# Loading x alone, a PSUM bank as scaling input, and earlier sums at the end of the softmax layers of a graph network

## The diff under test

Setup: the loads of indices, vectors and weights start once the fourth fifth of x is there; the maxima of x's rows come after the scales; ScalarE copies the first six transposed blocks; TensorE takes the small transposes of the checks at block 8 and not at block 4.

Softmax layers: at the step of the last pair, ScalarE copies the sums of the pair before ahead of the last exponential, TensorE turns two pairs, and VectorE adds up, divides and places three pairs ahead of the last product.

Nodes stages of the first two layers: ScalarE issues the stores of chunks 21 and 23, and the stores of SyncE are written out and no loop. Feeding stage: the activation goes to the other half of PSUM bank 4, the scaling reads it there and writes SBUF, and the next matmul into that bank waits for the scaling.

```diff
--- before.py
+++ after.py
@@ -368,6 +368,7 @@
             PART = TILES // 5
             STEP = 4
             STEPS = -(-TILES // STEP)
+            FIRST = 6
             hrow = [work[0:TILE, b, 0:STEP * D].rearrange("p (k d) -> p k d", k=STEP) for b in range(4)]
             table = msg_table.rearrange("(c p k) d -> p c (k d)", p=TILE, k=2)
 
@@ -375,6 +376,7 @@
                 return range(i * STEP, min((i + 1) * STEP, TILES))
 
             def sync(e, S):
+                e.wait_ge(S("x3"), 32)
                 e.dma_start(dst_i, a["dst_cols"].rearrange("p (g j) -> p g j", j=J)).then_inc(S("indices"), 16)
                 for h in range(2):
                     e.dma_start(row_i[h].bitcast(I32), a["dst_rows"][h * GT:(h + 1) * GT, :]).then_inc(S("indices"), 16)
@@ -399,13 +401,14 @@
 
             def dve(e, S):
                 for k in range(5):
-                    at = slice(k * PART, (k + 1) * PART)
                     e.wait_ge(S(f"x{k}"), 32)
-                    e.tensor_reduce(xmax[0:TILE, at], x_rows[:, at, :], AX, ALU.max).then_inc(S("xmax"), 1)
                     for t in range(k * PART, (k + 1) * PART):
                         e.bn_stats(rstat[:, t, :], x_rows[:, t, :]).then_inc(S("stats"), 1)
                 e.wait_ge(S("stats"), TILES)
                 row_scales(e, S)
+                for k in range(5):
+                    at = slice(k * PART, (k + 1) * PART)
+                    e.tensor_reduce(xmax[0:TILE, at], x_rows[:, at, :], AX, ALU.max).then_inc(S("xmax"), 1)
                 e.wait_ge(S("xmax"), 5)
                 e.tensor_tensor(xmax[0:TILE, :], xmax[0:TILE, :], sc[0:TILE, :], ALU.mult).then_inc(S("xmax"), 1)
                 e.wait_ge(S("xmax"), 6)
@@ -416,7 +419,7 @@
                 e.tensor_reduce(small[0:TILE, 11:12], xmax[0:TILE, :], AX, ALU.max).then_inc(S("max_col"), 1)
                 setup_dve(e, S)
                 shift_rest(e, S)
-                for i in range(STEPS):
+                for i in range(FIRST, STEPS):
                     n = len(tiles(i)) * TILE
                     e.wait_ge(S("turn"), i + 1)
                     e.tensor_copy(in_order(xT[:, i * STEP * TILE:i * STEP * TILE + n]), by_node(ps[4 + i % 4][:, 0:n])).then_inc(S("xT"), 1)
@@ -434,23 +437,30 @@
                         ins = e.activation(hrow[i % 4][:, k, :], x_rows[:, t, :], ACT.Relu, bias=sh[0:TILE, t:t + 1],
                                            scale=sc[0:TILE, t:t + 1])
                     ins.then_inc(S("h"), 1)
+                    k = i - 1
+                    if 0 <= k < FIRST:
+                        n = STEP * TILE
+                        e.wait_ge(S("turn"), k + 1)
+                        e.activation(in_order(xT[:, k * n:(k + 1) * n]), by_node(ps[4 + k % 4][:, 0:n]), ACT.Copy).then_inc(S("xT_first"), 1)
 
             def pe(e, S):
                 e.wait_ge(S("const"), 6)
                 for i in range(STEPS):
-                    if i == 4:
+                    if i == 8:
                         e.wait_ge(S("worst"), 1)
                         e.transpose(ps[0][0:1, 0:P], small[:, 8:9], ident[:, :]).then_inc(S("worst_row"), 1)
                         shift_pe(e, S)
                     e.wait_ge(S("h"), i + 1)
-                    if i >= 4:
-                        e.wait_ge(S("xT"), i - 3)
+                    if 4 <= i < FIRST + 4:
+                        e.wait_ge(S("xT_first"), i - 3)
+                    if i >= FIRST + 4:
+                        e.wait_ge(S("xT"), i - 3 - FIRST)
                     for k in range(len(tiles(i))):
                         ins = e.transpose(ps[4 + i % 4][:, k * TILE:(k + 1) * TILE], hrow[i % 4][:, k, :], ident[0:TILE, 0:TILE])
                     ins.then_inc(S("turn"), 1)
 
             names = ("zeros indices starts src weights vecs row_f rel relw rel_out const worst worst_row v x0 x1 x2 x3 x4 xmax "
-...
@@ -837,7 +847,14 @@
                     s = 2 * (i.off % SLOTS) + h
                     wait(e, S(f"gather{layer}_{s}"), i, 16, 64 - 16 * (i.off % SLOTS))
 
+                def copy_sums(k):
+                    wait(e, S("sums"), k)
+                    wait(e, S("turned"), k - 2)
+                    e.activation(by_node[k.off % 2], ps[k.off % 2][0:WW, 0:wide], ACT.Copy).then_inc(S("by_node"), 1)
+
                 def step(i):
+                    if i.base is None and i.off == LASTPAIR:
+                        copy_sums(i - 1)
                     if i.inside(NPAIR):
                         b = i.off % SLOTS
                         parts = halves(i)
@@ -857,11 +874,8 @@
                             if g == 0:
                                 wait(e, S(f"term_out{k.off % 2}"), k, 8, -8 * (k.off % 2))
                             e.activation(term_out[k.off % 2][:, g, :], ps[4 + g][:, :], ACT.Copy).then_inc(S("term"), 1)
-                    if (i - 1).inside(NPAIR):
-                        k = i - 1
-                        wait(e, S("sums"), k)
-                        wait(e, S("turned"), k - 2)
-                        e.activation(by_node[k.off % 2], ps[k.off % 2][0:WW, 0:wide], ACT.Copy).then_inc(S("by_node"), 1)
+                    if (i - 1).inside(NPAIR) and not (i.base is None and i.off == LASTPAIR):
+                        copy_sums(i - 1)
                     c = chunk(i, 3)
                     if c is not None:
                         wait(e, S("W1"), c, 1, SLOTS)
@@ -908,8 +922,9 @@
                             for t in range(2):
                                 ins = few0_of(e, ps[4 + g], t, er[k.off % SLOTS][:, g * J:(g + 1) * J, :])
                             ins.then_inc(S("few_e0"), 1)
-                    if (i - 2).inside(NPAIR):
-                        k = i - 2
+                    for k in [i - 2, i - 1] if i.base is None and i.off == LASTPAIR else [i - 2]:
+                        if not k.inside(NPAIR) or i.base is None and i.off == NPAIR:
+                            continue
                         wait(e, S("by_node"), k)
                         wait(e, S("agg0" if attr else "acc"), k - 2)
                         to, rows = turned(k)[0], by_node[k.off % 2]
@@ -953,11 +968,48 @@
                     e.tensor_scalar(er[k.off % SLOTS], bank[:, :].rearrange("p (j c) -> p j c", c=HALF), 0.0, None,
                                     ALU.max).then_inc(S("er"), 1)
 
+                at_node = {}
+
+                def add_up(k):
+                    b = k.off % SLOTS
+                    by = e.value_load(shifts[0:1, bass.ds(k.times(1), 1)], min_val=0, max_val=WW)
+                    wait(e, S("turned"), k)
+                    new = turned(k)[1].rearrange("p (k w) -> p k w", k=2)
+                    ins = e.tensor_tensor(sums[b][:, :, 0:WW], sums[b - 1][:, :, bass.ds(by, WW)], new, ALU.add)
+                    ins.then_inc(S("acc"), 1)
+                    w = at_node["w"] = e.value_load(starts[0:1, bass.ds(k.times(2), 1)], min_val=0, max_val=N - 1)
+                    if attr:
+                        wait(e, S("agg0"), k - 1)
+                        to = Z0[0:HALF, bass.ds(w, WW)]
+                        e.tensor_tensor(to, to, turned(k)[0][2][0:HALF], ALU.add).then_inc(S("agg0"), 1)
+                    wait(e, S("acc"), k)
+                    e.reciprocal(aggr[b], sums[b][:, 0, 0:WW]).then_inc(S("over"), 1)
+
+                def divide(k):
+                    b = k.off % SLOTS
+                    wait(e, S("over"), k)
+                    e.tensor_tensor(aggr[b], aggr[b], sums[b][:, 1, 0:WW], ALU.mult).then_inc(S("quot"), 1)
+                    if k.base is None and k.off == 0:
+                        e.wait_ge(S("kept"), 1)
+
+                def place(k):
+                    w = at_node["w"]
+                    wait(e, S("quot"), k)
+                    wait(e, S("node"), k - 1)
+                    e.tensor_tensor(acc[:, 0, bass.ds(w, WW)], aggr[k.off % SLOTS], xT_all[:, bass.ds(w, WW)],
+                                    ALU.add).then_inc(S("node"), 1)
+
                 def step(i):
                     if i.base is None and i.off == 0:
                         onehot_of(i)
                         if attr:
                             first_layer(i)
+                    last = i.base is None and i.off in (LASTPAIR, NPAIR + 1, NPAIR + 2)
+                    if i.base is None and i.off == LASTPAIR:
+                        for k in range(LASTPAIR - late, LASTPAIR):
+                            add_up(At(None, k))
+                            divide(At(None, k))
+                            place(At(None, k))
                     if i.inside(NPAIR):
                         b = i.off % SLOTS
                         parts = halves(i)
@@ -966,32 +1018,19 @@
                             m = pair_rows[:, b, lo:hi, 0:D]
                             e.scalar_tensor_tensor(out=m, in0=m, scalar=EPS_MSG, in1=pair_rows[:, b, lo:hi, D:2 * D], op0=ALU.add,
                                                    op1=ALU.mult).then_inc(S("mexp"), 2 // len(parts))
```

(54 more changed lines are left out.)

## What the kernel has to compute

```python
h = relu(layernorm(x))
for i in range(3):                       # first block: three softmax layers
    msg = relu(h[src]) + 1e-7
    out = softmax_aggregate(msg, dst, n) + h
    t = out @ W1[i] + b1[i]
    t = relu(batchnorm(t) * gamma[i] + beta[i])
    h = relu(t @ W2[i] + b2[i])
x = x + h
h = relu(layernorm(x)); e = edge_attr    # second block: three edge layers
for nw, ew, fnw, fnb, few, feb, g, b in layers:
    hn = relu(h @ nw.T); he = relu(e @ ew.T)
    agg = segment_sum(he, dst, n)
    e = relu(concat(hn[src] + hn[dst], he) @ few.T + feb)
    h = relu(concat(agg, hn) @ fnw.T + fnb) * g / sqrt(1 + eps) + b
out = x + h
```

## The kernel as it stood

| | |
|---|---|
| time, median of 3 runs | 5527.75 us (5517.56 to 5538.65) |
| time of the profiled execution | 5523.97 us |
| its span | 5522.2 us |
| mean granted clock of TensorE | 0.807 |
| busy PE, PEld, DVE, ACT, POOL | 63%, 43%, 40%, 27%, 62% |
| chain that ended last | unknown queue 27%, issue 19%, PE 16%, POOL 12%, ACT 8%, DVE 6% |
| gathers of the softmax layers, L826 | 2,496, mean 1,001 ns |
| one-hot sums, L900 | 4,992, mean 485 ns |

### Profiler output for the unedited kernel

One profiled execution on the slowest core, in us unless ns is written; L12 is line 12 of the kernel. 1 busy time (PEld: TensorE's weight loads), 2 busy tenths in 40 slices (PEclk: granted clock), 3 DMA queues, 4 the chain that ended last, 5 costly groups with the idle time before them and its releaser, 6 DMA issues.

```text
span 5522.2 us, 71343 instructions
## 1 busy us (share of the span) xinstructions
PE 3455.5 (63%) x17394; PEld 2364.3 (43%) x17394; DVE 2206.2 (40%) x4688; ACT 1493.5 (27%) x3168; POOL 3418.3 (62%) x3517
## 2 busy tenths in 40 slices
PE   4566666566666566667545454444657777777777
PEld 2333334334444344444323233222545555555555
DVE  4333334334333333333323232222735555555555
ACT  2111111113222222222311111111524444444444
POOL 4676667664666666665566666666365555555552
PEclk8777777777778777878766676677879999999998
DMA  4222222222333333333211111111354444444442
GB/s 114 65 67 67 69 65 70 66 67 60 112 106 112 97 113 104 107 108 106 57 45 46 46 46 45 45 45 46 101 136 124 123 127 125 126 128 123 126 127 77
DMA packets 335582, 488.20 MB, mean 88 GB/s; under 512 B 105489, under 2 KB 223636, under 8 KB 335483
## 3 DMA queue, kind: packets, MB, share of 16 engines
q0 software_dynamic: 119808, 245.58, 17.5%
q1 hardware_dynamic: 214905, 238.28, 14.5%
q10 hardware_dynamic: 770, 3.20, 0.2%
HBM read 403.96 MB, written 82.79 MB: 88 GB/s over the span
## 4 chain that ended last, share of the span: by engine, by line
another core or an unknown queue 27%; issue 19%; PE 16%; POOL 12%; ACT 8%; DVE 6%; DVEq 2%; SPq 1%; ACTq 0%; DMA 0%; POOLq 0%
POOL ring L826 12%; PE ps L900 8%; ACT ring L848 1%; ACT work L1535 1%; ACT xT L1547 1%; DVE xT L1586 1%; PE ps L1481 1%; PE ps L1498 1%; ACT xT L1542 1%; PE ps L1487 1%; ACT ring L1526 1%; PE ps L1450 1%; PE ps L1469 1%; DVE spare L1574 1%
## 5 line engine op out<-in xcount | busy, mean ns | idle before, releaser
L826 POOL DMA_INDIRECT ring<-msg_table,idx_ring x2496 | 2499.5, 1001 | 1241.5 <-issue 751.3
L900 PE MATMUL ps<-ring,onehot 128*84 128x256 f32 (+1 forms) x4992 | 1625.2, 485 | 1033.4 <-issue 544.2
L900 PEld LDWEIGHTS ps<-ring,onehot 128*84 128x84 f32 x4992 | 914.9, 189 | 1707.2 <-issue 1179.4
L724 POOL DMA_INDIRECT ring<-h_table,idx_ring x832 | 825.5, 992 | 596.7 <-issue 207.6
L967 DVE SCALAR_TENSOR_TENSOR ring<-ring 128x1024 f32<-128x1024 f32 x315 | 382.6, 1215 | 1386.7 <-ACT ring L848 910.4
L864 ACT ACTIVATE work<-ps 84x256 f32<-84x256 f32 (+1 forms) x312 | 123.1, 395 | 2500.6 <-remote 1774.9
L848 ACT ACTIVATE ring<-ring,negc 128x1024 f32<-128x1024 f32 x315 | 356.7, 1133 | 388.5 <-DMA ring<-msg_table,idx_ring 379.7
L953 DVE TENSOR_SCALAR ring<-ps 128x512 f32<-128x512 f32 x208 | 139.3, 670 | 764.5 <-remote 638.3
L1481 PE MATMUL ps<-work,mats 128*128 128x512 f32 x416 | 243.2, 668 | 207.2 <-ACT work L1552 121.1
L1625 DVE TENSOR_TENSOR xT<-ring,xT 128x512 f32<-128x512 f32 x208 | 144.1, 693 | 482.8 <-ACT xT L1547 424.3
L916 PE MATMUL ps<-ident,work 84*128 84x84 f32 x312 | 82.4, 265 | 361.1 <-ACT work L864 286.8
(11 more groups left out here) (214 smaller groups left out, 4290.7 us busy)
## 6 DMA issues: line engine op xcount, KB each, us to landing
work<-in_edge_attr SPq DMA_DIRECT2D x208, 256.0 KB
e_few<-spare SPq DMA_DIRECT2D x104, 512.0 KB
xT<-e_few SPq DMA_DIRECT2D x208, 256.0 KB
ring<-msg_table,idx_ring POOLq DMA_INDIRECT x2496
spare<-rel_rows SPq DMA_DIRECT2D x208, 126.0 KB
ring<-h_table,idx_ring POOLq DMA_INDIRECT x832
window<-h_parts SPq DMA_DIRECT2D x624, 15.8 KB
h_parts<-onehot SPq DMA_DIRECT2D x25, 252.0 KB
```

What stands on the lines that cost most here:

```text
L724: e.indirect_dma_start(out=dst[:, s, j, :], out_offset=None, in_=table, in_offset=bass.IndirectOffsetOnAxis(ap=idx_ring[:, s, j:j + 1], ax ...
L826: e.indirect_dma_start(out=msg[:, s, j, :], out_offset=None, in_=msg_table, in_offset=bass.IndirectOffsetOnAxis(ap=idx_ring[:, s, j:j + 1] ...
L900: ins = e.matmul(bank[0:WW, 0:wide], hot[b][:, t, :], pair_rows[:, b, t, 0:wide], start=(t == 0), stop=(t == 2 * J - 1))
```

## Measured

The kernel needs nearly the same time, 0.3% more.

| | before | after |
|---|---|---|
| time, median of 26 runs each | 5530.61 us | 5546.06 us |
| ratio, 95% interval | | 1.003 (1.002 to 1.004) |
| span of the profiled execution | 5522.2 us | 5569.5 us |
| mean granted clock of TensorE | 0.807 | 0.808 |

The account below looks back on a forecast made before the run. Untouched gathers were taken to pace the softmax and edge layers, so the change acts only at stage edges: -6 +5 +3 -2 = 0. Predicted 5,527 us, 8 times in 10 between 5,495 and 5,555.

Parts of the forecast that it names:

- setup: Setup stage: x lands earlier, maxima move behind the scales and six copies go to ScalarE; 6 us shorter.
- shared stores: Stores shared between queues in two nodes stages: 1 us less per layer, twice, -2 us in the sum.
- softmax ends: Ends of the softmax layers: last product about 6 us later, 5 us less behind it; 3 us longer in sum.
- feeding: Feeding stage: scaling from PSUM gets faster but the next fnw0 matmul waits for it; first steps grow, 5 us longer.
- where the last gather lands late: Softmax layer whose last gather comes late: its end was to change by near nothing, against about 2 us longer in layer 0.
- longer idle times ended by an unknown queue: Slower case: moved code lengthens these idle times, 27% of the chain; time near 5,560 us; slower overall 0.14.
- 4 us lost in every softmax layer: Other slower case: all three softmax layers lose 4 us; time near 5,560 us; slower overall 0.14.

## Afterwards

### Why the prediction missed the loss

The kernel became slower, 5546.06 us against 5530.61 (ratio 1.003, 1.002 to 1.004), because two parts of the change made TensorE wait longer, mostly for VectorE: at the ends of the three softmax layers, 20 to 24 us in sum, and in the feeding stage, 13 us. With both parts put back the kernel took 5571.52 us, where the whole change on that chip took 5601.68 and the kernel before 5584.93. So the two parts cost 30 us there, and their stretches of the trace grew by 33. The forecast was no change, 5527 us, with -6 for setup, -2 for the shared stores, +3 for the softmax ends and +5 for feeding. Each sign was right; the sum failed by its sizes.

**The softmax ends: +3 forecast, +20 to +24 measured.** This is the step that failed most. The forecast held that the last sums start about 6 us later, and that 5 us come back because three additions behind them shrink to one. The start was right: in layer 0 the sums began 0.2 us after the copy of the pair before, and now 6.6. The return was wrong. Of the additions that the change moves forward, VectorE had done those of the two older pairs (from 1274.32 and 1277.00) beside TensorE's last sums (1274.88 to 1279.80); they cost nothing there. Behind the sums layer 0 had 5.5 us left before and has 3.9 now: 1.6 us less, and not 5. I counted hidden work as if it had stood in series. From the copy to the end that layer took 10.6 us and takes 16.9, 6.3 more where 2 were forecast. Layer 2 lost 6.9, though the forecast had near nothing where the last gather lands late: in the kernel before, ScalarE waited 3.96 us there for a gather, and in the changed kernel's profile no engine does. With two additions moved behind the product again, and nothing else, the ends took 40.8 us in sum; four profiles with all three ahead gave 55.0 to 59.0, and the kernel before 35.0. That shows the additions as the larger part.

**TensorE runs slower behind the gap.** The 16 matmuls of the last sums in layer 0 took 4.92 us at a mean granted clock of 0.90 before, and 6.37 at 0.70 after 5.43 us of idle; in layer 1 it was 3.72 at 1.00, and 5.59 at 0.65 after 5.89 us of idle. The views of busy time by stretch show it (the third number from the end is the granted clock). First the kernel before: the last sums of layer 0, then in layer 1 the stretch ahead of them and they themselves. Then the changed kernel, the last sums of layers 0 and 1.

```profile
1274.80:1279.80 5.00, 5.00 (x22) 2.91 (x19) 3.50 (x11) 1.05 (x3) 0.00 (x0) 0.90 0.02 3
...
2604.00:2610.90 6.90, 6.45 (x30) 4.53 (x28) 2.22 (x6) 2.25 (x6) 0.00 (x0) 1.00 0.20 76
2610.90:2614.70 3.80, 3.72 (x17) 2.75 (x18) 1.74 (x6) 0.04 (x1) 0.00 (x0) 1.00 0.37 138
```
```profile
1272.70:1279.10 6.40, 6.37 (x16) 3.16 (x16) 0.48 (x1) 0.00 (x0) 0.00 (x0) 0.70 0.01 3
...
2641.30:2646.90 5.60, 5.59 (x17) 3.69 (x18) 1.07 (x2) 0.00 (x0) 0.00 (x0) 0.65 0.01 1
```

The clock has the levels 1.2 and 2.4 GHz, 0.5 and 1.0 here, so these means lie between. In these two layers that is 1.5 and 1.9 us, a term that the forecast lacked. No run shows that the moved additions alone do this: with two of them behind the product again, layer 0's last sums still took 6.88 us at 0.65, after 4.05 and 0.74 us of idle.

**Layer 1 lost more, 9.6 us.** There, TensorE turns the copied sums only behind matmuls that wait for ScalarE's copies of another result. These copies, with the exponential, now stand behind the copy of the sums, and TensorE idles 2.26 us for them. In the changed kernel the copy of the sums is at 2629.26 and the turning of two pairs starts at 2634.95, 5.7 us later; the additions ahead of the last product wait for it. Before, TensorE turned the older pair 1.5 us after the copy (2610.14 after 2608.61), and the last but one pair only behind the last sums, at 2616.23, where nothing ahead of these sums waited for it. The last sums start 12.0 us after the copy, and 2.4 before. With two additions behind the product they start 5.6 us after it, so part of this layer's loss stays.

The lines of TensorE (L565 in the changed kernel are the matmuls that wait), first before, then after:

```profile
2610.14 0.24 PE L916 MATMUL ps<-ident,work 84*128 84x84 f32 x1
...
2616.23 0.24 PE L916 MATMUL ps<-ident,work 84*128 84x84 f32 x1
```
```profile
2631.49 3.65 PE L565 MATMUL ps<-ring,mats 128*128 128x256 f32 x8 [2.26 <-ACT spare L876]
...
2634.95 0.26 PE L931 MATMUL ps<-ident,work 84*128 84x84 f32 x1
```

The forecast took this layer for one like the others.

**Feeding: +5 forecast, +13 measured.** The mechanism held, the size did not. Reading PSUM frees the scaling from GpSimd, 0.54 us in all 25 steps instead of about 1.6 in most; but the next matmul into that bank waits for it, and turning, two copies, scaling and TensorE's remaining work stand in a row. From scaling to scaling, the step came out at 3.8 to 3.9 us, not at 3.6, in most of the stage. The first six steps grew by 7.6 us, where 5 were forecast, and the other eighteen by 6.4, where nothing was; the stage's end gave 1 us back. The scaling's 0.54, not 0.41, is part of the difference; the rest was not taken apart. With the matmul alternating between two banks the stage took 97.0 us, against 114.8 with the change and 101.8 before: the order was the cost, not PSUM.

The Trainium skill, "SBUF — State Buffer", section "Who interferes with whom", says that a VectorE operation which uses both port pairs and a GpSimd operation block one another outright; the 1.58 us of a scaling that takes 0.41 alone agrees. The Trainium skill, "VectorE: DVE Perf Modes", section "Why PSUM operands drop a tier", says that a PSUM operand keeps an fp32 operation at its slowest mode; 0.54 against 0.41 agrees with it. And the Trainium skill, "PSUM — Partial Sum Buffer", section "PSUM bank collisions raise a hardware error", says that two engines must not touch one bank on the same partitions at once; by that rule the wait goes only with a second bank. No run here shows a collision.

**Setup: -6 forecast, -3.5 measured.** x landed early as forecast and the first activation came 8.7 us sooner. ScalarE then waited 6.65 us for the stores of its buffers, because SyncE issues these only behind the stores of the index work, from 33.36 on. So TensorE came late to the small transposes, now at block 8, VectorE waited 4.13 us for them, and the shift ended at 47.22 us, not at about 42. The gain came behind the shift, 11.6 us before and 5.6 now, where VectorE copies seven blocks and not thirteen. **Shared stores: -2 forecast, -7.1 measured** in the two stages (47.3 to 43.9 and 47.0 to 43.3), and -5.0 to -7.4 in the six other profiles with these stores; SyncE's stores had ended these stages, and they are now shared and written out; the two were not tried apart.

**What stays open.** The terms add up to +22 to +26 us, -3.5 - 7.1 + 13 + 20 to 24, and 15 were measured. The loops of the softmax and edge layers scatter more than that between profiles, so whether they give some us back, or the sum is off, isn't settled. The 36 us that the profiles show in the second softmax layer do not go with the change: on one chip that stage took 1297.6 us with the two parts put back and 1304.8 with the whole change, 7 us more, about what its end alone lost; on another it took 1320.3 with the softmax layers as before, and 1297.5 to 1319.0 with changed ones.

The forecast also named a way to end slower: longer idle times ended by an unknown queue, or 4 us lost in every softmax layer. The second came about, with 6 to 10 us in each. But 4 us in every layer are 9 more than the sum had, which gives about 5,537 us and not the 5,560 that stood beside it. The first is not shown: that queue's share of the chain was 27% before and 31% after, but on the chip of the last comparison 33% with both parts put back and 35% with the whole change.

### What to carry to other kernels

Before moving work forward "into a wait", look at which engine works in that time and what the moved work ran under; here additions that ran beside 5 us of matmuls cost nothing, and ahead of the matmuls' input each cost about 2.7 us, in which TensorE idled. A bank that takes both an operation's input and the next matmul's output makes a chain of two engines; give it a second bank first. Where loops scatter by more than the effect, time the parts taken out together, and read each part's length from its own stretch of the trace.

### What the runs showed of the hardware

The scaling of 128x250 values from PSUM took 0.54 us in every one of 25 steps with GpSimd at work; from SBUF it took 0.41 alone and up to 1.6 beside GpSimd. The same kernel before took 5530.61, 5582.66 and 5584.93 us in three groups of runs, a spread of 1%, more than three times what the change did.
